# Gates in four column groups read from PSUM, masked keys copied by DMA, row constants by ACT's queue, warming matmuls 4 and 1

**Profiler page.** The page is one execution under the profiler, slowest core; times in us unless marked ns, Lnnn a source line. Parts: engine busy times, 40 slices in busy tenths (PEclk is TensorE's granted clock), DMA queues, the critical chain, the costliest instruction groups (busy, mean ns, idle before and its releaser), DMA issues.

```text
span 175.8 us, 3375 instructions
## 1 busy us (share of the span) xinstructions
PE 153.6 (87%) x1111; PEld 110.3 (63%) x1111; DVE 114.8 (65%) x334; ACT 112.2 (64%) x236; POOL 110.1 (63%) x108
## 2 busy tenths in 40 slices
PE   6489799989798897997996997988996999999992
PEld 3135576767656666765875664746784788887840
DVE  1626763599679996899879998852339633643611
ACT  2335664855667648885764558719798877877811
POOL 5191397112279190793999929956792797987920
PEclk9969957999999999999999999999999999999999
DMA  4999000000000000000000000000000495796012
GB/s 163 251 342 340 15 0 4 2 0 4 2 0 4 0 0 4 0 0 2 6 4 0 0 2 4 2 0 0 0 4 5 130 233 124 197 231 174 27 33 60
DMA packets 9744, 10.40 MB, mean 59 GB/s; under 512 B 608, under 2 KB 6752, under 8 KB 9728
## 3 DMA queue, kind: packets, MB, share of 16 engines
q1 hardware_dynamic: 9584, 9.64, 20.6%
q10 hardware_dynamic: 144, 0.56, 0.8%
HBM read 9.08 MB, written 1.11 MB: 58 GB/s over the span
## 4 chain that ended last, share of the span: by engine, by line
PE 42%; POOL 20%; DVE 17%; issue 10%; ACT 7%; DMA 3%; DVEq 0%; POOLq 0%; ACTq 0%
POOL D L425 5%; POOL keys L417 4%; DMA x_sb<-x 3%; PE pQK L842 2%; PE pE L956 2%; POOL y L439 2%; PE pE L958 2%; PE pE L957 2%; POOL x_sb L444 2%; DVE C L1160 2%; PE pT L984 2%; PE pT L986 2%; PE pT L985 2%; POOL y L434 2%; PE pH L984 2%
## 5 line engine op out<-in xcount | busy, mean ns | idle before, releaser
L425 POOL TENSOR_SCALAR_AFFINE_SELECT D<-D 128x1024 f32<-128x1024 f32 x16 | 18.0, 1127 | 32.6 <-ACT D L592 32.6
L1160 DVE TENSOR_TENSOR C<-pQK,D 128x1024 f32<-128x1024 f32 x16 | 19.4, 1213 | 8.4 <-PE pQK L842 5.2
L842 PE MATMUL pQK<-qT,keys 32*128 32x128 f32 x256 | 19.5, 292 | 1.6 <-POOL keys L417 0.8
L679 ACT ACTIVATE sel<-spares 128x512 fp32r<-128x512 f32 x29 | 18.2, 626 | 4.2 <-PE pH L986 2.2
L842 PEld LDWEIGHTS pQK<-qT,keys 32*128 32x128 f32 x256 | 16.5, 194 | 5.7 <-issue 5.7
L1297 DVE TENSOR_TENSOR spares<-pQK,spares 128x512 f32<-128x512 f32 x16 | 10.9, 683 | 11.9 <-PE pQK L939 6.0
L592 ACT ACTIVATE D<-pE 128x1024 f32<-128x1024 f32 x16 | 16.2, 1013 | 3.4 <-PE pE L823 3.4
L417 POOL TENSOR_SCALAR keys<-ctxT,parity 128x512 f32<-128x512 f32 x8 | 14.2, 1778 | 5.2 <-DVE parity L1323 5.2
L480 POOL TENSOR_TENSOR Mst<-spares,sel 128x512 fp32r<-128x512 f32 x10 | 13.0, 1301 | 5.7 <-ACT sel L679 5.7
L480 POOL TENSOR_TENSOR Gst<-spares,sel 128x512 fp32r<-128x512 f32 x10 | 12.9, 1293 | 3.1 <-ACT sel L679 2.8
L819 PE MATMUL pE<-sel,Gst 128*128 128x256 f32 x64 | 12.2, 315 | 2.7 <-DVE Gst L1123 2.5
(11 more groups left out here) (183 smaller groups left out, 408.2 us busy)
## 6 DMA issues: line engine op xcount, KB each, us to landing
keys<-gate_rows_hbm SPq DMA_DIRECT2D x8, 256.0 KB, 5.8
x_sb<-x SPq DMA_DIRECT2D x4, 256.0 KB, 7.3
ctxT<-ctx_cols SPq DMA_DIRECT2D x4, 256.0 KB, 7.7
ctx_sb<-ctx_rows SPq DMA_DIRECT2D x4, 256.0 KB, 7.1
D<-gate_rows_hbm SPq DMA_DIRECT2D x4, 256.0 KB, 4.7
C<-gate_rows_hbm SPq DMA_DIRECT2D x4, 256.0 KB, 6.7
out<-spares SPq DMA_DIRECT2D x3, 256.0 KB, 6.3
up_sb<-up_w SPq DMA_DIRECT2D x1, 576.0 KB, 7.0
```

Source lines behind the costliest of these rows:

```text
L425: nc.gpsimd.affine_select(out=d, in_=d, pattern=[[0, UHEADS * TILES], [1, P]], compare_op=ALU.is_ge, fill=0.0, base=0, channel_multiplier= ...
L679: nc.scalar.activation(gact_hi[n % 3], gact[n % 4], ACT.Copy).then_inc(gact_hi_ready, 1)
L842: last = nc.tensor.matmul(pQK[:, 2 * group + e, k, :], keys[rows, e, a + k * P:a + (k + 1) * P], qT[rows, i % 2, t:t + P], start=True, sto ...
L1160: nc.vector.tensor_tensor(C[:, u % 2, :, :, :].rearrange(flat), pQK[:, :, :, :].rearrange(flat), D[:, u % 2, :, :, :].rearrange(flat), ALU ...
```

**Starting point.**

| | before |
|---|---|
| median of 3 runs | 177.91 us (177.76 to 179.33) |
| profiled execution | 177.85 us, span 175.8 us, mean granted clock 0.97 |
| PE busy | 153.6 us (87%) |
| DVE busy | 114.8 us (65%) |
| ACT busy | 112.2 us (64%) |
| POOL busy | 110.1 us (63%) |
| chain that ended last | PE 42%, POOL 20%, DVE 17%, issue 10%, ACT 7%, DMA 3% |
| POOL keys, line 417 | 8 operations, 14.2 us busy, 1778 ns mean; 4% of the chain |
| DMA rate, slices 1 to 4 of 4.4 us | 163, 251, 342, 340 GB/s |

**Task.**

```python
# attention (q from layernorm(x), k = v = context), then a residual
gate_in = concat([q, k, v])                    # [B, S, 384]
ig = gate_in @ igate_w.T + igate_b             # one row per head
fg = gate_in @ fgate_w.T + fgate_b
F = cumsum(log_sigmoid(fg))
log_D = where(causal, F[s] - F[t] + ig[t], -inf);  m = max(log_D, -1)
D = exp(log_D - m)
C = (q @ k.T / sqrt(16)) * D
h = C / (max(|sum(C)|, exp(-m)) + 1e-6) @ v
x = x + headwise_norm(h) * norm_w
# feed-forward: layernorm, 2 shared and 16 routed experts (top 4), exact gelu, residual
```

**Change tried.**

- The gate weights get 32-column windows. PE writes four column groups of one PSUM bank (input gates of the two sequences in rows 0 and 32, forget gates in rows 64 and 96), in the bank of the queries for every pair but the first. ACT reads |z| and relu(-z) straight from PSUM, DVE reads the input gates there. The steps for the minimum and for z and ig go.
- The row tiles grow from 16 to 40 rows (heads of the second sequence at row 32).
- Masked keys: SyncE copies each head's 16 rows from HBM into a zeroed tile, 8 copies of 32 KB a pair; GpSimd's multiplications go, its memsets of the key tile come.
- ACT issues six small copies for the gate bias and the spreading matrix; the selection matrix is made from the identity.
- The warming matmuls before the first transposes go from 3 to 4, those before the first exponents from 3 to 1.

```diff
-        WARM_UP, WARM_GATES, HOLD = 3, 3, 2
+        WARM_UP, WARM_GATES, HOLD = 4, 1, 2
-        gates_psum = pH[1][:, 2 * P:4 * P]
+        def gates_psum(i):
+            return pH[1][:, 2 * P:4 * P] if i == 0 else pS[:, 0:2 * P]
 # sync: loads
-            for i in range(3):
-                load_pair(i)
+            def load_keys(i):
+                sp.wait_ge(keys_zeroed, min(i, 1) + 1)
+                cols = slice(i * PTOK, (i + 1) * PTOK)
+                for head in range(HEADS):
+                    rows = slice(head * HD, (head + 1) * HD)
+                    sp.dma_start(keys[rows, head % 2, cols], ctx_cols[rows, cols]).then_inc(keys_loaded[i], 16)
+            load_pair(0)
+            load_keys(0)
+            load_pair(1)
+            load_keys(1)
             sp.dma_start(up_sb[:, :], up_w).then_inc(weights_loaded, 16)
             sp.dma_start(down_sb[:, :, :], down_w).then_inc(weights_loaded, 16)
-            load_pair(3)
+            for i in range(2, PAIRS):
+                load_pair(i)
+                load_keys(i)
 # gpsimd
-            def split_keys(i):
...
-                for e in range(2):
-                    last = nc.gpsimd.tensor_scalar(keys[:, e, cols], ctxT[:, cols], parity[:, e:e + 1], None,
-                                                   ALU.mult)
+            nc.gpsimd.memset(keys[:, :, 0:PTOK], 0.0).then_inc(keys_zeroed, 1)
...
+            nc.gpsimd.memset(keys[:, :, PTOK:], 0.0).then_inc(keys_zeroed, 1)
 # scalar
+            act_e.wait_ge(rows_zeroed, 1)
+            for bb in range(2):
...
+                act_e.dma_start(gbias[above, :], consts[0:HEADS, b_at:b_at + 2]).then_inc(rows_loaded, 16)
+                act_e.dma_start(gbias[here, :], consts[32:32 + HEADS, b_at:b_at + 2]).then_inc(rows_loaded, 16)
+                act_e.dma_start(spread[here, :], consts[bb * HEADS:(bb + 1) * HEADS, s_at:s_at + 2 * P]
+                                ).then_inc(rows_loaded, 16)
             act_e.wait_ge(dve_consts, 1)
             first_rstd(0)
 # scalar: take_gates
-                    act_e.wait_ge(gate_steps, GATE_STEPS * i)
-                nc.scalar.activation(z[:, :], gates_psum[0:ROWS, :], ACT.Identity, bias=const("gbias")[0:ROWS, :])
-                nc.scalar.activation(ig[:, :], gates_psum[32:32 + ROWS, :], ACT.Identity,
-                                     bias=const("gbias")[32:32 + ROWS, :]).then_inc(gates_ready, 1)
-                act_e.wait_ge(gates_ready, i + 1)
-                nc.scalar.activation(soft[:, :], z[:, :], ACT.Abs).then_inc(softplus_steps, 1)
+                    act_e.wait_ge(gate_steps, GATE_STEPS * (i - 1) + F_STEP)
+                else:
+                    act_e.wait_ge(dve_consts, 3)
+                fgate = gates_psum(i)[ROW_LO:BOTH, :]
+                nc.scalar.activation(soft[:, :], fgate, ACT.Abs, bias=gbias[ROW_LO:BOTH, 0:1]).then_inc(softplus_steps, 1)
+                nc.scalar.activation(below[:, :], fgate, ACT.Relu, scale=-1.0, bias=ngbias[ROW_LO:BOTH, :])
 # tensor: gates
-                for bb in range(2):
-                    a = i * PTOK + bb * SEQ
-                    nc.tensor.matmul(gates_psum[0:48, :], gwc[:, bb, :], ctxT[:, a:a + SEQ],
-                                     start=(bb == 0), stop=False)
+                for c in range(4):
+                    a = i * PTOK + (c % 2) * SEQ
+                    w = slice(32 - 32 * (c // 2), 64 - 32 * (c // 2))
+                    nc.tensor.matmul(bank[32 * c:32 * c + 32, :], gwc[:, w], ctxT[:, a:a + SEQ],
+                                     start=True, stop=False, skip_group_check=True)
 ... (the same for the queries)
 # tensor: products, heads, turn_rows
-                pe.wait_ge(keys_ready, i + 1)
+                pe.wait_ge(keys_loaded[i], 16 * HEADS)
-                if u % 4 == 1 and u < 4 * (PAIRS - 1):
-                    pe.wait_ge(gates_ready, u // 4 + 2)
+                if u == 1:
+                    pe.wait_ge(gate_steps, G_STEP)
+                if i == 0:
+                    pe.wait_ge(rows_loaded, 16 * 6)
 # vector: gate_rows
-                nc.vector.tensor_scalar(zmin[:, :], z[:, :], 0.0, None, ALU.min).then_inc(gate_steps, 1)
-                nc.vector.tensor_tensor_scan(Frow[:, :], zmin[:, :], soft[:, :], 0.0, ALU.add,
-                                             ALU.subtract).then_inc(gate_steps, 1)
+                nc.vector.tensor_tensor_scan(nF[:, :], below[:, :], soft[:, :], 0.0, ALU.add,
+                                             ALU.add).then_inc(gate_steps, 1)
-                nc.vector.tensor_tensor(Grow[:, :], ig[:, :], Frow[:, :], ALU.subtract).then_inc(gate_steps, 1)
+                nc.vector.scalar_tensor_tensor(out=Grow[:, :], in0=gates_psum(i)[0:SPAN, :], scalar=gbias[0:SPAN, 0:1],
+                                               in1=nF[:, :], op0=ALU.add, op1=ALU.add).then_inc(gate_steps, 1)
 # vector: start
+            dve.wait_ge(rows_loaded, 16 * 6)
+            nc.vector.tensor_scalar(ngbias[:, :], gbias[:, 0:1], -1.0, None, ALU.mult).then_inc(dve_consts, 1)
+            each = ident.rearrange("p (x b v) -> p x b v", x=2, b=2)[:, :, :, 0:HEADS]
+            nc.vector.tensor_tensor(selrow[:, :, :], each[:, 0, :, :], each[:, 1, :, :], ALU.add).then_inc(dve_consts, 1)
...
```

More of the change, by code:

```diff
@@ L29 @@
 LO = 32
+SPAN = 32 + HEADS
+ROW_LO = 64
+BOTH = ROW_LO + SPAN
 EXPERTS, TOPK, HID = 16, 4, 64
@@ L48 @@
     CONSTS += _width
-MIN_STEP, F_STEP, G_STEP, M_STEP, SUM_STEP, NEGC_STEP, GATE_STEPS = 1, 2, 3, 4, 5, 6, 6
+F_STEP, G_STEP, M_STEP, SUM_STEP, NEGC_STEP, GATE_STEPS = 1, 2, 3, 4, 5, 5
 N_NEG, N_MAX, N_EPS, N_INV, N_SCALED, N_SUM, N_CENTRED, N_VAR, NORM_STEPS = 1, 2, 3, 4, 5, 6, 7, 8, 8
@@ L83, in build @@
         esel = sb("esel", [P, EXPERTS, HID], F32R)
-        parity = sb("parity", [P, 2])
-        gwc = sb("gwc", [P, 2, 48])
-        gwq4 = sb("gwq4", [P, 2, 48])
+        gwc = sb("gwc", [P, 64])
+        gwq4 = sb("gwq4", [P, 64])
+        selrow = sb("selrow", [P, 2, HEADS])
+        gbias = sb("gbias", [P, 2])
+        ngbias = sb("ngbias", [P, 1])
+        spread = sb("spread", [SPAN, 2 * P])
         up_hi = sb("up_hi", [P, CHUNKS * P], F32R)
@@ L99, in build @@
         qT = sb("qT", [P, 2, PTOK])
[L101 to L111, removed]
+        soft = sb("soft", [SPAN, SEQ])
+        below = sb("below", [SPAN, SEQ])
+        nF = sb("nF", [SPAN, SEQ])
+        Grow = sb("Grow", [SPAN, SEQ])
+        Mrow = sb("Mrow", [SPAN, SEQ])
+        FM = sb("FM", [SPAN, SEQ])
+        negc = sb("negc", [SPAN, 1])
+        rowq = sb("rowq", [BOTH, SEQ])
+        erow = sb("erow", [SPAN, P])
         Gst = sb("Gst", [P, 2, SEQ], F32R)
         Mst = sb("Mst", [P, 2, SEQ], F32R)
-        tokq = sb("tokq", [P, 2, TILES, 48])
+        tokq = sb("tokq", [P, 2, TILES, 4, HEADS])
         qdec = sb("qdec", [P, 2, 2, P])
@@ L222, in build @@
         qT_ready = sem("qT_ready")
-        parity_ready = sem("parity_ready")
-        keys_ready = sem("keys_ready")
+        keys_zeroed = sem("keys_zeroed")
+        keys_loaded = [sem(f"keys_loaded{i}") for i in range(PAIRS)]
         gates_in_psum = sem("gates_in_psum")
-        gates_ready = sem("gates_ready")
+        rows_zeroed = sem("rows_zeroed")
+        rows_loaded = sem("rows_loaded")
         softplus_steps = sem("softplus_steps")
@@ L408, in values @@
                                       ctx_sb[:, t, :].rearrange("p t (h d) -> p t h d", d=HD)).then_inc(vx_ready, 1)
-            def split_keys(i):
[L412 to L415, removed]
-                for e in range(2):
-                    last = nc.gpsimd.tensor_scalar(keys[:, e, cols], ctxT[:, cols], parity[:, e:e + 1], None,
-                                                   ALU.mult)
-                last.then_inc(keys_ready, 1)
             def causal(u):
@@ L488, in _ @@
             nc.gpsimd.memset(vx[:, :, :, :, HD:HD + 1], 1.0).then_inc(vx_zeroed, 1)
-            split_keys(0)
+            nc.gpsimd.memset(keys[:, :, PTOK:], 0.0).then_inc(keys_zeroed, 1)
             values(0)
@@ L492, in _ @@
             values(1)
-            split_keys(1)
             for v in range(SLOTS):
@@ L508, in _ @@
                     values(i + 1)
-                    split_keys(i + 1)
                 for j in range(PAIRS):
@@ L564, in take_gates @@
                 act_e.wait_ge(softplus_steps, 3 * i + 2)
-                nc.scalar.activation(soft[:, :], soft[:, :], ACT.Ln, bias=one1[0:ROWS, :]).then_inc(softplus_steps, 1)
+                nc.scalar.activation(soft[:, :], soft[:, :], ACT.Ln, bias=one1[0:SPAN, :]).then_inc(softplus_steps, 1)
             def high_rows(i):
@@ L573, in high_rows @@
                     act_e.wait_ge(E_in_psum, 4 * (i - 1))
-                nc.scalar.activation(Gst[0:ROWS, i % 2, :], Grow[:, :], ACT.Copy).then_inc(split_hi, 1)
+                nc.scalar.activation(Gst[0:SPAN, i % 2, :], Grow[:, :], ACT.Copy).then_inc(split_hi, 1)
                 act_e.wait_ge(gate_steps, GATE_STEPS * i + M_STEP)
```

(81 more changed lines are left out.)

**Outcome.** New time over old: 0.965, so faster.

The changed kernel takes 172.73 us (median of 4 runs, 170.94 to 173.87) against 178.19 us before (4 runs): ratio 0.965, 95% interval 0.9553 to 0.9747, faster. The ratios here leave out each kernel's slow runs (over 1.5% above its fastest), the medians do not, so the two can differ where a kernel's runs scatter.

The account below looks back on a forecast made before the run. Bound by a chain across engines, not one engine; 1.7 (start) + 2.0 (later gates) + 2.6 (keys) = 6.3 us, less about 0.5 us for warming, makes 5.8 us: 177.9 to 172.1 us, range 168.5 to 175.8.

Parts of the forecast that it names:

- Start: At the kernel's start: gates end about 1.2 us earlier and one ACT operation of 0.48 us goes; 1.7 us gained.
- Column groups: At the start: eight column-group matmuls replace four gate matmuls (1.87 + 0.96 us), estimated at 0.6 us for 256 columns warm.
- Warming: Before the exponents: one warming matmul after the products instead of three leaves PE idle, losing about 0.5 us.
- Gates in later pairs: Each later pair: gates give PE about 1 us back, 0.7 us of it on the path, three times: 2 us.
- pair 1's keys: Pair 1's masked keys leave GpSimd where PE, at 0.58 of its clock, sets the pace: nothing counted.
- Keys: Pairs 2 and 3: causal mask no longer waits for GpSimd's keys, Gst shortens; 1.3 us each, 2.6 us together.
- The other side: First 30 us: ACT's late small copies and longer low clock lose 4 us; 179.5 us in all; chance of slower 0.06.

**Why the prediction was right, and where its terms missed.**

The prediction was 172.1 us with a range of 168.5 to 175.8 us; the kernel took 172.73 us. Direction and size are right, but several terms missed on both sides and the misses cancelled. That the number is off by only 0.6 us is in part luck.

The main cause of the gain is the gate path: gate matmuls in four column groups, read straight from PSUM, with one ACT operation and a DVE minimum fewer. Alone on the old kernel it gives a ratio of 0.9839 (0.9752 to 0.9925), 1.6% or 2.9 us; added to the keys' copies it takes the ratio from 0.9904 to 0.9729 (1.8%), with intervals that do not touch. The keys' copies alone give 0.9904 (0.9857 to 0.9951), 1.0% or 1.7 us, and added to the gate path they take the ratio from 0.9839 to 0.9729 (1.1%, intervals overlap). So with the old warming counts the two parts add up: 0.9839 times 0.9904 is 0.9744. The new warming counts then add 0.8% (0.9729 to 0.965), which the intervals don't separate from nothing.

With the new warming counts the parts do not simply add. With these counts and the gate path in place and only the keys back on GpSimd the kernel took 177.19 us, ratio 0.9908 (0.9846 to 0.9971), so in that company the copies are worth 2.6%, and without the copies the new counts bring nothing. In the trace of that kernel (a run of 179.05 us) the first query-key products waited 2.1 us for GpSimd's first keys, and PE ran at half clock from 14 to 28 us; in the changed kernel it did so from 14.5 to 21.4 us. That these two things are the reason was not tried. The finished kernel without the gate path was not run, so what that path is worth there is not measured, and it was not taken apart into its own pieces.

A rival cause is the granted clock itself, which differs from run to run. Single runs whose mean granted clock was the same, 0.967 to 0.971, took 170.94 and 172.3 us for the changed kernel, 172.83 us with the old warming counts, 174.62 us with the keys back on GpSimd, 174.94 us for the gate path alone, 176.66 and 177.47 us for the copies alone, and 176.96 to 179.56 us before, most of them near 178.3 us. The gate path is the largest step here too: 3.4 us alone and 3.8 to 4.6 us on top of the copies, with one or two runs behind each figure.

In what follows a unit is half the heads of one sequence; a pair of sequences has four units, 0 to 3 for the first pair, and the lead is how much earlier the exponential of D starts in the trace. Gst is the low part of G, which the matmuls for the exponents need.

- **Start, forecast 1.7 us.** The step was: gates 1.2 us earlier, one ACT operation of 0.48 us less. The gates ended 1.9 us earlier (10.53 against 12.42 us) and the first exponential of D began 2.3 us earlier (17.21 against 19.53 us). The column groups came out as estimated: four matmuls of 256 columns took 0.64 us where 0.6 us was forecast. What the step did not price is the clock, 1.00 instead of 0.63 from 8.5 to 12.5 us. With the warming matmuls put back to 3 and 3 it was 0.62 there, and the first exponential began at 18.14 us, 1.4 us earlier than before: a little less than forecast.
- **Column groups.** The page "TensorE: Matmul & The Clock Gate" of the Trainium skill, section "Part 3: Packing small matmuls — row/col tiling", says that column tiles run at the same time in the array and gives 2.38 times for three of them. The trace agrees in kind: at the full clock two plain matmuls of 48 output rows took 1.06 us, four grouped ones of 32 rows 0.64 us.
- **Warming, forecast as a loss of 0.5 us.** The sign is not borne out. Putting 3 and 3 back made the changed kernel slower by 1.6 us in the median (0.8% by the ratios, unresolved). The kernel before with 4 and 1 took 177.55 against 178.17 us. The loss that was feared exists, but as a move: in the traces PE ran at half clock from 14.5 to 21.4 us instead of 21.7 to 28.5 us, and the lead dropped from 2.3 to 1.2 us at unit 1 and was 4.35 us at unit 3.
- **Gates in later pairs and pair 1's keys, forecast 0.7 us a pair and nothing.** By unit 3 the lead was 4.35 us, where the start, the warming and one pair's gates were to give 1.9 us. The gate matmuls of pair 1 are shorter by about 1.1 us (1.30 and 1.03 us for the two halves before, at the end of the half-clock stretch, 0.64 and 0.61 us after). The rest seems to go with where the half clock lies, which the sum did not have: with the warming counts back at 3 and 3, the same gates and the same copies, PE ran at half clock from 18.4 to 28.6 us in the trace (a run of 175.52 us) and the lead at unit 3 was 1.41 us. So the traces do not show how much of the 4.35 us is the gates' own.
- **Keys, forecast 1.3 us for each of two boundaries.** That the causal mask waited for GpSimd was read rightly. The chain that ended last ran through the keys at both boundaries (3.08 and 3.12 us), and the mask waited 1.4 and 3.4 us for GpSimd there, against 0.1 and 1.7 us after. The second half of the step failed in its reading: it laid Gst's 1.18 us (instead of 0.42 us) to the keys on GpSimd. The keys ended at 56.44 us, before Gst began at 56.59 us; what ran beside Gst was the causal mask (56.41 to 57.49 us). Without the keys the mask starts earlier and runs beside the running maximum: with the keys' copies as the only change the maximum took 1.46 instead of 0.68 us, in the changed kernel 1.19 us. From the sum to Gst the rows of pair 2 shortened by 0.64 us (3.50 to 2.86 us). Nor does pair 3 repeat this: Gst took 0.41 us there before and 1.13 us after, and from the sum to Gst the rows became longer (3.04 to 3.96 us). From unit 3 to unit 12 the lead grew by 2.55 us, gates and keys together, where 4.0 us was forecast.
- **The rule behind the moved collision.** "SBUF — State Buffer" of the Trainium skill, section "Who interferes with whom", says that a DVE instruction with two SBUF inputs contends with a GpSimd instruction that reads SBUF, and that the order of issue decides who blocks. By that rule a collision is not removed but moved when the GpSimd operation moves. The trace agrees: the running maximum and Gst each take 0.4 to 0.7 us alone and 1.1 to 1.5 us beside the mask.
- **The other side, 179.5 us.** ACT's six small copies were issued by 4.05 us and the dependent DVE step ran at 8.84 us, ahead of the gates, so nothing waited for late rows. The longer low clock did show, but in other kernels: the gate part alone ran in 174.91, 174.94, 182.64 and 188.81 us, and in the trace of the 182.64 us run the clock was at 0.50 for over 20 us after PE had idled 1.71 us. With three unused matmuls put at each boundary between pairs it ran in 175.33 to 177.3 us, and the traced run was at the full clock from 30 us on. Why the fall lasts 20 us in one run and is absent in another was not tried.

**What to carry to other kernels.**

When an engine's work is taken away, look for what on the same chain ran beside it and what will run beside its neighbours next: a collision of DVE and GpSimd moves with the operation that starts it, and where one boundary has it the next may not. Price a part both alone and in company, and name the company: the copies of the keys were worth 1.0% on the old kernel, 1.1% on top of the new gates, and 2.6% on top of the new gates and the new warming counts. And where PE is left with less work, look at the spread of the runs and at their granted clock as well as at the best time.

**What was unexpected of the hardware.**

Nine matmuls without any use, three at each of three boundaries (1.56 us for three in the trace), showed no cost: the ratio is 0.9845 with them and 0.9839 without, where each interval reaches 0.6 to 0.9% to either side. At the boundary where PE had waited 1.71 us for the product C, it waited 0.23 us behind them. The fastest runs are 175.33 us with them and 174.91 us without, so a small cost is not excluded. Widening the row operations from 16 to 40 partitions showed none: the sum took 0.68 us in both, the running maximum beside nothing else 0.68 us in both. Reading the input gates from PSUM made that one DVE step 0.48 instead of 0.42 us.
